# Plain scatters for the first 72 expert tiles of a decoder layer, adding scatters for the last 56

## What was changed

The first 72 tiles scatter without adding to a new array `slots`, where each pair of token and pick has a row of its own, so no such scatter waits for another, only for the one eight tiles back (its semaphore). The row numbers that the router sends along are now those of `slots`; a tile from 72 on subtracts an offset to get the token's row in `parts`. The last 56 tiles add to three arrays in turn. From tile 84 on SyncE loads `slots` in 24 pieces of 512 KB (two picks of a chunk of tokens each), and VectorE adds each piece to the sum in two instructions, between its work on the tiles. The closed first array, its load and its addition are gone. While the 24 row scatters go out, two output scatters follow each of the last 12 row scatters instead of one. The zero fill of self-attention has 48 pieces of 256 KB for `slots` more and 17 of 128 KB for `parts` fewer.

```diff
-LANES = 4
+LANES = 3
+PLAIN = 72
+SLOT_ROWS = PLAIN * P
...
+                    elif s < LANES * (1 + TILES) + TOP_K * TILES // 2:
+                        n = SLOT_ROWS + 2 * P * (s - LANES * (1 + TILES))
+                        sp.dma_start(slots[n:n + 2 * P, :].rearrange("(n p) d -> p n d", p=P),
+                                     blank[:, 0:D].unsqueeze(1).to_broadcast([P, 2, D])).then_inc(filled, 16)
...
-    CLOSED = 104
-    LANE_OF = [t % LANES if t < CLOSED else 1 + (t - CLOSED) % (LANES - 1) for t in range(N_TILES)]
...
-    FIRST_LANE_AT = {112: 0, 115: 1, 118: 2, 121: 3}
+    SLOT_RING = 4
+    SLOT_LOADS = [(c, k) for c in range(TILES // CHUNK) for k in range(0, TOP_K, 2)]
+    SLOTS_FROM = PLAIN + 12
+    SLOT_LOAD_AT = [SLOTS_FROM + 9 * n // 5 for n in range(len(SLOT_LOADS))]
+    SLOT_ADD_AT = [t - 2 for t in SLOT_LOAD_AT]
...
-                if t in FIRST_LANE_AT:
...
+                if t == SLOTS_FROM:
+                    for n in range(PLAIN - SCATTERS, PLAIN):
+                        tile_landed(sp, n)
+                for n, (c, k) in enumerate(SLOT_LOADS):
+                    if SLOT_LOAD_AT[n] == t:
+                        if n >= SLOT_RING:
+                            sp.wait_ge(slot_added, n - SLOT_RING + 1)
+                        sp.dma_start(slot_part[:, n % SLOT_RING, :, :],
+                                     slot_rows[:, k:k + 2, c * CHUNK * D:(c + 1) * CHUNK * D]
+                                     ).then_inc(parts_in[n % SLOT_RING], 16)
...
         def send_tile(pool, t):
-            if BEFORE_IN_LANE[t] is not None:
-                tile_landed(pool, BEFORE_IN_LANE[t])
+            if t >= PLAIN + LANES:
+                tile_landed(pool, t - LANES)
+            elif t >= SCATTERS:
+                tile_landed(pool, t - SCATTERS)
             pool.wait_ge(own_ready, t + 1)
             pool.wait_ge(y_ready, t + 1)
+            if t < PLAIN:
+                pool.indirect_dma_start(
+                    out=slots, out_offset=bass.IndirectOffsetOnAxis(ap=dest[:, t:t + 1], axis=0),
+                    in_=y[t % Y_RING][:], in_offset=None).then_inc(y_sent[t % SCATTERS], 16)
+                return
             pool.indirect_dma_start(
-                out=parts[LANE_OF[t]], out_offset=bass.IndirectOffsetOnAxis(ap=dest[:, t:t + 1], axis=0),
+                out=parts[t % LANES], out_offset=bass.IndirectOffsetOnAxis(ap=dest[:, t:t + 1], axis=0),
                 in_=y[t % Y_RING][:], in_offset=None, compute_op=ALU.add).then_inc(y_sent[t % SCATTERS], 16)
...
                 if n >= ALONE:
-                    send_tile(pool, n - ALONE)
+                    for tile in range(2 * (n - ALONE), 2 * (n - ALONE) + 2):
+                        send_tile(pool, tile)
...
+                if t >= PLAIN:
+                    slot_no = xs[:, i:i + 2, D + 2 * TOP_K:]
+                    dve.tensor_tensor(slot_no, slot_no, slot_base[:].unsqueeze(1).to_broadcast([P, 2, TOP_K]),
+                                      ALU.subtract)
...
+            def add_slots(n):
+                c, i = SLOT_LOADS[n][0], n % SLOT_RING
+                dve.wait_ge(parts_in[i], 16 * (n // SLOT_RING + 1))
+                chain.then_wait(dve.tensor_tensor(tokens(c), tokens(c), slot_part[:, i, 0, :], ALU.add))
+                chain.then_wait(dve.tensor_tensor(tokens(c), tokens(c), slot_part[:, i, 1, :], ALU.add))
+                dve.nop().then_inc(slot_added, 1)
...
+                if t == SLOT_ADD_AT[0]:
+                    dve.wait_ge(acc_in, 16 * LAST)
+                for n in range(len(SLOT_LOADS)):
+                    if SLOT_ADD_AT[n] == t:
+                        add_slots(n)
...
-            for b in range(B):
-                held = own_x[:] if b == LAST else acc[:, TT * b:TT * (b + 1), :]
-                last = dve.tensor_tensor(held, held, first_lane[:, TT * b:TT * (b + 1), :], ALU.add)
```

More of the change, by code:

```diff
@@ L104, in layernorm, with self_attention @@
     return last
-def self_attention(nc, held, x, wq, wk, wv, wo, bo, bias_rev, ext_scratch, x1, rows, parts):
+def self_attention(nc, held, x, wq, wk, wv, wo, bo, bias_rev, ext_scratch, x1, rows, parts, slots):
     STEPS = PAIRS * TT
@@ L318, in run_sync @@
             sp.wait_ge(x1_out, 16 * B)
-            sp.wait_ge(filled, 16 * (STEPS * B + 1 + LANES * (1 + TILES)))
+            sp.wait_ge(filled, 16 * (STEPS * B + 1 + LANES * (1 + TILES) + TOP_K * TILES // 2))
         def run_gpsimd(pool):
@@ L1026, in route_consts @@
                 numbered(trash_at, [[P * TOP_K, ROUTED * TT], [P, TOP_K]], TRASH, 1)
-                numbered(meta[:, :, 2, :], [[1, ROUTED * TT], [0, TOP_K]], SPARE, TILES)
+                numbered(meta[:, :, 2, :], [[1, ROUTED * TT], [B * T, TOP_K]], SLOT_ROWS, TILES)
                 pool.nop().then_inc(route_const, 1)
@@ L1705, in cross_attention, with experts @@
                 first_norm, Kept(x_sb, cls, bias_row, router_in, through, stored, sent_ready))
-def experts(nc, held, kept, sent, x2, gate_up_p, down_p, rows, parts, picked, out):
+def experts(nc, held, kept, sent, x2, gate_up_p, down_p, rows, parts, slots, picked, out):
     SENTINELS = 2
@@ L1749, in experts @@
     CHUNK = 2
-    CLOSED = 104
-    LANE_OF = [t % LANES if t < CLOSED else 1 + (t - CLOSED) % (LANES - 1) for t in range(N_TILES)]
-    BEFORE_IN_LANE = [max((n for n in range(t) if LANE_OF[n] == LANE_OF[t]), default=None) for t in range(N_TILES)]
-    LAST_IN_FIRST = max(t for t in range(N_TILES) if LANE_OF[t] == 0)
-    FIRST_LANE_AT = {112: 0, 115: 1, 118: 2, 121: 3}
+    SLOT_RING = 4
[3 more added lines that the diff above has]
+    SLOT_ADD_AT = [t - 2 for t in SLOT_LOAD_AT]
     SUMS_PE = [1, 4]
@@ L1783, in experts @@
         first_row = sb("first_row", [P, 2])
-        skip("end_consts", 2432)
+        slot_base = sb("slot_base", [P, TOP_K])
+        skip("end_consts", 2400)
         skip("x")
@@ L1822, in experts @@
         steer = sb("steer", [1, 2 * N_TILES], I32)
-        first_lane = sb("first_lane", [P, TILES, D])
+        slot_part = sb("slot_part", [P, SLOT_RING, 2, CHUNK * D])
         skip("to_send")
@@ L1843, in experts @@
         acc_in = sem("acc_in")
-        lane_in = sem("lane_in")
+        slot_added = sem("slot_added")
         w_in = sem("w_in")
@@ L1887, in part @@
         def part(c, lane, n=1):
-            at = (c * (LANES - 1) + lane - 1) * CHUNK * D
+            at = (c * LANES + lane) * CHUNK * D
             return w_all[:, at:at + n * CHUNK * D]
@@ L1899, in parts_landed @@
         def parts_landed(eng, c):
-            eng.wait_ge(parts_in[c], 16 * (LANES - 1))
+            eng.wait_ge(parts_in[c], 16 * (LANES + len(SLOT_LOADS[c::SLOT_RING] if c < SLOT_RING else ())))
+        slot_rows = slots[SLOT_ROWS:, :].rearrange("(k p t) d -> p k (t d)", k=TOP_K, p=P)
         def lane_rows(lane):
@@ L1938, in run_sync @@
             for c in range(TILES // CHUNK):
-                for lane in range(1, LANES):
+                for lane in range(LANES):
                     sp.dma_start(part(c, lane), lane_rows(lane)[:, c * CHUNK * D:(c + 1) * CHUNK * D]
@@ L1972, in more_consts @@
             numbered(trash_at[:], [[P * TOP_K, TT], [P, TOP_K]], TRASH + TT * LAST * TOP_K * P, 1)
-            numbered(spare_no[:], [[1, TT], [0, TOP_K]], SPARE + TT * LAST, TILES)
+            numbered(spare_no[:], [[1, TT], [B * T, TOP_K]], SLOT_ROWS + TT * LAST, TILES)
+            numbered(slot_base[:], [[B * T, TOP_K]], SLOT_ROWS - SPARE, 0)
             numbered(tile_no[:], [[0, 1]], 0, 1)
-            numbered(spare_at[:], [[0, N_TILES]], 0, 1)
+            numbered(spare_at[:, 0:PLAIN], [[P, PLAIN]], 0, 1)
+            numbered(spare_at[:, PLAIN:], [[0, N_TILES - PLAIN]], 0, 1)
             chain.then_wait(pool.tensor_scalar(is_late[:], tile_no[:], float(EARLY), None, ALU.is_ge))
@@ L2042, in run_gpsimd @@
                 if n >= ALONE:
-                    send_tile(pool, n - ALONE)
-            for t in range(TT * TOP_K - ALONE, N_TILES):
-                send_tile(pool, t)
+                    for tile in range(2 * (n - ALONE), 2 * (n - ALONE) + 2):
+                        send_tile(pool, tile)
+            for tile in range(2 * (TT * TOP_K - ALONE), N_TILES):
+                send_tile(pool, tile)
         def run_tensor(pe):
@@ L2140, in run_tensor @@
                     pe.wait_ge(out_ready, SUM_ORDER.index(SUMS_PE[n - 2]) + 1)
-                for lane in range(1, LANES):
+                for lane in range(LANES):
                     last = pe.matmul(banks[:, n % 2, 0:CHUNK * D], ident[:], part(c, lane),
-                                     start=(lane == 1), stop=(lane == LANES - 1))
+                                     start=(lane == 0), stop=(lane == LANES - 1))
                 last.then_inc(sum_psum, 1)
@@ L2331, in run_vector @@
                                                 op0=ALU.mult, op1=ALU.add)
-            chain.then_wait(last)
-            dve.wait_ge(acc_in, 16 * LAST)
-            dve.wait_ge(lane_in, 16 * B)
```

(18 more changed lines are left out.)

## The computation

```python
logits = x @ classifier_weight.T
scores = softmax(logits)
_, topk_idx = top_k(scores + bias, 6)
w_full = zeros((T, 40)).at[arange(T)[:, None], topk_idx].add(take(scores, topk_idx) * 2.5)
out = x * w_full[:, 32:].sum(-1, keepdims=True)
for e in range(32):
    gate, up = split(x @ Wgu[e].T, 2)
    out = out + w_full[:, e][:, None] * (silu(gate) * up @ Wd[e].T)
x = x + out.reshape(x.shape)          # x here: the layer's running value; the experts read its layernorm
```

## Baseline

| | before |
|---|---|
| median of 3 runs | 1419.43 us (1419.26 to 1422.08) |
| the profiled execution's own time / its span | 1421.16 us / 1419.4 us |
| busy in the span: PE, DVE, ACT, POOL | 1232.5, 707.8, 872.1, 781.5 us |
| output scatters (POOL): count, busy, start of the first and last | 128, 200.6 us, 1131.6 and 1389.1 us |
| DMA: HBM read, written | 66.81 MB, 118.51 MB |

### Profiler output for the unedited kernel

The page is one execution under the profiler, slowest core; times in us unless marked ns, Lnnn a source line. Parts: engine busy times, 40 slices in busy tenths (PEclk is TensorE's granted clock), DMA queues, the critical chain, the costliest instruction groups (busy, mean ns, idle before and its releaser), DMA issues.

```text
span 1419.4 us, 27726 instructions
## 1 busy us (share of the span) xinstructions
PE 1232.5 (87%) x8682; PEld 744.2 (52%) x8682; DVE 707.8 (50%) x2326; ACT 872.1 (61%) x1693; POOL 781.5 (55%) x810
## 2 busy tenths in 40 slices
PE   6999999999999868999999999997985589989282
PEld 4666766776775644433433343332324478877270
DVE  6675566476556475531362136253512456555164
ACT  5666456456556256689679967996891257766150
POOL 2776576566557124552266045514457478888871
PEclk9999999999999988999999999998997789999695
DMA  7976566355457210000110010105327379998788
GB/s 247 340 246 218 177 226 231 138 183 182 149 174 234 73 40 25 24 16 17 38 33 23 2 45 3 33 20 190 156 81 287 100 148 159 171 175 150 127 146 252
DMA packets 156290, 187.18 MB, mean 132 GB/s; under 512 B 12368, under 2 KB 145632, under 8 KB 155504
## 3 DMA queue, kind: packets, MB, share of 16 engines
q1 hardware_dynamic: 133104, 155.10, 33.9%
q0 software_dynamic: 23040, 30.26, 12.2%
HBM read 66.81 MB, written 118.51 MB: 131 GB/s over the span
## 4 chain that ended last, share of the span: by engine, by line
PE 55%; issue 11%; ACT 11%; DVE 8%; POOL 6%; DMA 5%; another core or an unknown queue 2%; SPq 1%; ACTq 0%; POOLq 0%; DVEq 0%
PE sa_pf L348 10%; ACT xa_probs L1390 7%; PE xa_banks L1229 7%; PE xa_banks L1244 6%; PE sa_po L423 5%; PE sa_ps L397 5%; PE xa_banks L1112 4%; PE sa_ptr L408 4%; PE sa_pf L381 4%; PE mo_banks L2111 3%; DMA parts<-mo_y,mo_dest 3%; DMA mo_xs<-rows 2%; POOL rows L1034 2%; POOL parts L2028 1%
## 5 line engine op out<-in xcount | busy, mean ns | idle before, releaser
L1390 ACT ACTIVATE xa_probs<-xa_banks 128x1024 f32<-128x1024 f32 (+1 forms) x416 | 402.6, 1045 | 96.0 <-PE xa_banks L1229 86.7
L335 POOL TENSOR_SCALAR sa_probs<-sa_probs,sa_recip 128x128 f32<-128x128 f32 (+3 forms) x256 | 275.5, 1090 | 175.9 <-DVE sa_recip L586 175.7
L466 ACT ACTIVATE sa_probs<-sa_probs,sa_neg_max 128x128 f32<-128x128 f32 (+3 forms) x256 | 141.9, 555 | 148.1 <-DVE sa_neg_max L523 148.0
L1244 PE MATMUL xa_banks<-xa_probs,xa_v_one 128*17 128x512 f32 (+1 forms) x1664 | 220.5, 602 | 6.9 <-ACT xa_q_aug L1336 4.6
L2028 POOL DMA_INDIRECT parts<-mo_y,mo_dest x128 | 200.6, 1567 | 44.6 <-issue 26.2
L1229 PE MATMUL xa_banks<-xa_q_aug,xa_k_aug 32*128 32x512 f32 (+1 forms) x1664 | 154.4, 445 | 25.4 <-ACT xa_probs L1390 11.2
L2111 PE MATMUL mo_banks<-mo_xs_t,mo_gu 128*128 128x128 f32 x1024 | 139.1, 280 | 10.4 <-issue 8.7
L523 DVE CUSTOM_DVE_ANT_0 sa_probs<-sa_ps,sa_toeplitz 128x128 f32<-128x128 f32 (+3 forms) x256 | 115.5, 487 | 38.2 <-PE sa_ps L397 35.4
L2111 PEld LDWEIGHTS mo_banks<-mo_xs_t,mo_gu 128*128 128x128 f32 x1024 | 128.0, 196 | 11.7 <-issue 11.6
L1229 PEld LDWEIGHTS xa_banks<-xa_q_aug,xa_k_aug 32*128 32x128 f32 (+1 forms) x1664 | 62.1, 181 | 119.7 <-ACT xa_probs L1390 79.3
L2168 ACT ACTIVATE mo_gu<-mo_w_all 128x512 f32 x128 | 80.7, 630 | 56.7 <-issue 48.3
(11 more groups left out here) (327 smaller groups left out, 2217.4 us busy)
## 6 DMA issues: line engine op xcount, KB each, us to landing
rows<-sa_blank SPq DMA_DIRECT2D x128, 548.0 KB, 3.6
mo_xs<-rows SPq DMA_DIRECT2D x128, 137.0 KB
parts<-sa_blank SPq DMA_DIRECT2D x68, 128.0 KB, 3.9
xa_raw<-in_ctx_t SPq DMA_DIRECT2D x24, 256.0 KB, 2.8
mo_w_all<-parts SPq DMA_DIRECT2D x24, 256.0 KB, 6.4
mo_w_all<-in_gate_up_p SPq DMA_DIRECT2D x2, 2816.0 KB
sa_toeplitz<-extended_bias SPq DMA_DIRECT2D x8, 512.0 KB, 7.7
mo_w_all<-in_down_p SPq DMA_DIRECT2D x2, 2048.0 KB
```

What stands on the lines that cost most here:

```text
L335: pool.tensor_scalar(probs[:, t % SLOTS, 0:w], probs[:, t % SLOTS, 0:w], recip[:, col:col + 1], None, ALU.mult).then_inc(probs_ready, 1)
L466: act.activation(probs[:, t % SLOTS, 0:w], probs[:, t % SLOTS, 0:w], ACT.Exp, bias=neg_max[:, i:i + 1], scale=-1.0, accum_out=sums[:, i:i ...
L1244: last = pe.matmul(banks[32 * i:32 * i + XD + 1, 6 + group % 2, :], v_one[b % 2][0:m, c, 4 * g + i, :], probs[0:m, (2 * j + i // 2) % RING ...
L1390: act.activation(probs[0:m, n % RING, :, :], banks[0:m, 2 * (n % 3):2 * (n % 3) + 2, :], ACT.Exp).then_inc(probs_ready, 1)
```

## Measured

Run time went up by 0.95%.

The changed kernel takes 1433.99 us (median of 10 runs, 1429.4 to 1436.12) where the one before takes 1419.66 us beside it: a ratio of 1.0095, 95% interval 1.008 to 1.0109. It is slower by about 14 us, and 38 us above the forecast. The profiled execution took 1436.24 us, its span 1434.5 us.

What follows compares the result with a forecast made beforehand. TensorE was to bound the first 72 tiles (to 1247 us), GpSimd's adding scatters the last 56 (to 1349 us at best): 1419.4 - 40 + 15 (slot loads) + 2 (VectorE's additions), about 1396 us, range 1378 to 1412 us.

Steps and rivals of the forecast that it cites:

- The cost of a plain scatter: Expert stage, GpSimd: a scatter that doesn't add takes 0.979 us, about 1.23 us from one issue to the next.
- The step that failed: First 72 tiles: TensorE bounds them, about ten tiles along at 1150 us and reaching tile 72 near 1247 us.
- TensorE's pace itself: Expert stage: TensorE alone could do a tile in 1.56 us, from 154 matmuls in 20 us at 12 a tile.
- The late part: Last 56 tiles, adding: end at 1349 us at best; slot loads beside them add some 15 us, VectorE's additions at most 2.
- GpSimd's own 102: Last 56 tiles: GpSimd's adding scatters at 1.82 us a tile, from TensorE's tile 72 near 1247 us to 1349 us.
- The side sum for VectorE: Late tiles: 48 additions of 0.69 us, 33 us beside some 0.95 us a tile, near 1.85 us a tile.
- The way to slower that was named: Last 56 tiles: slot loads raise an add's landing to 7.14 us, 2.9 us a tile, end near 1440 us; slower 0.08.

## Afterwards

### Why the prediction was wrong

- **The cost of a plain scatter was right.** It was put at 0.98 us of GpSimd and 1.23 us from one to the next; 0.962 and 1.27 us were measured.
- **The step that failed: that TensorE, freed of GpSimd, would go through the first 72 tiles at the pace of its best stretch, and the 72nd scatter start near 1247 us.** It started at 1278.0 us, 31 us later, almost where it had been (1281.0 us). The forecast took all engines but GpSimd to be untouched by what GpSimd issues. Plain scatters issued every 1.27 us made the other engines stop for 2 to 4 us at a time with their inputs ready. With the same scatters in adding form, one each 1.86 us, TensorE reached tile 72 19 us earlier, at 139.2 instead of 158.2 us after the first of the late row scatters. Fills on GpSimd that only set plain scatters further apart moved tile 28 from 79.6 us (1.27 us apart) to 68.4 (1.57 us) and 58.3 us (1.78 us). So by this comparison about 19 of the missing 31 us are these stops (158.2 less 139.2). No run separates the other 12, but two terms are seen that the forecast put at nothing. The 72nd scatter came 5.6 us behind TensorE's start of tile 72. And the rows of tile 40 are loaded only when the last row scatter has landed; with two output scatters behind each of the last 12, that one started at 1188.1 us instead of 1168.0, and where the scatters were 1.78 us apart and the stops gone, TensorE waited 10.1 us for it. TensorE's pace itself was put right at 1.56 us a tile: with the scatters 1.78 us apart it took 1.55 us a tile from tile 12 to 28, and again from 40 to 72.
- **The trace before had a sign of it that was not read.** While 13 row scatters went out at 1.27 us each, from 1115 to 1131 us, TensorE needed 37 us for its first 12 tiles, and ScalarE sat idle 16 us in four gaps that no visible instruction ended. Where adding and row scatters alternated afterwards, TensorE came near its full pace: 143 matmuls from 1150 to 1170 us, 154 in its best 20 us. Two of the row scatters, the four gaps and that stretch in the trace before:

```profile
1117.62 0.96 POOL L2039 DMA_INDIRECT rows<-mo_packed,mo_place_i  x1 [0.30 <-issue]
1118.88 0.96 POOL L2039 DMA_INDIRECT rows<-mo_packed,mo_place_i  x1 [0.30 <-issue]
```

```profile
1120.59 0.28 ACT L2183 ACTIVATE mo_silu<-mo_banks 128x128 f32<-128x128 f32 x1 [3.04 <-remote]
...
1124.17 0.38 ACT L2161 ACTIVATE mo_xs_t<-mo_banks 128x256 f32<-128x256 f32 x1 [2.30 <-remote]
1131.21 0.28 ACT L2183 ACTIVATE mo_silu<-mo_banks 128x128 f32<-128x128 f32 x1 [6.66 <-remote]
...
1136.86 0.39 ACT L2161 ACTIVATE mo_xs_t<-mo_banks 128x256 f32<-128x256 f32 x1 [4.09 <-remote]
```

```profile
1150.00:1170.00 20.00, 18.82 (x143) 16.71 (x142) 11.86 (x48) 12.64 (x34) 16.04 (x13) 1.00 0.82 174
```

- **The late part: right cause, size too small.** The loads beside the last 56 tiles were charged 15 us on top of GpSimd's own 102, the additions 2 us: 119 us. It took 126.5 us, 18.4 more than in the kernel before (108.1). With loads and additions left out it took 107.8 us, with the loads alone 122.1 us. The loads cost 14.3 us, as charged; what was mis-sized is the ground that they stand on, 1.93 us a tile in the kernel before over these tiles and not 1.82. The last 4 us (126.5 less 122.1) are the additions or spread; the runs with additions have 120.6 to 126.5 us. The side sum for VectorE, 33 us of additions beside 0.95 us a tile as "near 1.85 us a tile", does not come out: over the some 43 tiles that have them it gives 1.72 us. Nothing in the forecast time goes by it but the 2 us.
- **The way to slower that was named holds in kind, not in size.** It had each add wait for the one three tiles back, at 2.9 us a tile if the loads delayed its landing, and 1440 us. GpSimd did wait for such adds, 15.0 us in all where it had been 2.8, but a tile took 2.26 us (126.5 / 56). That its 1440 us lies near the measured 1434 is luck: it was reached with a first part that ends at 1247 us, and that part ended 31 us later.
- **The main cause of the measured outcome:** the 24 slot loads, 12.6 MB, beside DMA engines that were already 0.94 busy without them (1.10 with them), cost about 14 of the 18 us lost late, and the faster scatters, which were to pay for them, brought only 3 us, since they were issued so close that they stopped the engines that feed them. With loads and additions left out the kernel takes 1.0017 times as long as before (0.9994 to 1.0039): no gain to set against the loads.

The DMA engines are shared between GpSimd's scatters and SyncE's loads. The Trainium skill says so on its page "DMA: Bandwidth & Descriptors", section "Issuing engines are not separate DMA queues": transfers run on the same 16 engines and interleave, whichever engine started them. The trace agrees: with the loads from SyncE GpSimd waited 16.8 us for adds under way, without them 0.4 us, and the share rose from 0.94 to 1.10. Whether the engines or the memory behind them held the adds up, no run tells apart.

What exactly in the chip holds the engines up while plain scatters go out close together is open. It isn't the DMA engines' mean share (0.47 in the stretch with the stops, 0.81 in the same stretch with adding scatters and no stops), and in the stop shown no load of instructions is seen: from 1146 to 1154 us only the queues of GpSimd's and SyncE's transfers moved packets. All runs of five or six scatters at 1.27 us in the changed kernel have row scatters among them; from 1192 to 1278 us, where only output scatters went out, no more than two steps of 1.27 us followed each other, and ScalarE's gaps stayed at 2.3 us or less. Whether a long run of output scatters alone does the same is therefore not shown. The same page, section "SWDGE vs HWDGE vs iDMA", says that a packet of a DMA that GpSimd issues takes preferably up to 4096 B. The trace agrees for the plain output scatters: the software queue moved the same 30.26 MB in 16,128 packets instead of 23,040, 96 fewer for each tile that no longer adds, which is 32 packets of 4,096 B where the adds have 128 of 1,024 B. The row scatters' packets, of 4,384 B, are a little over it. The packets alone don't make the stops, since the same ones 1.78 us apart made none; whether their size has a part in them wasn't tried.

### What to carry to other kernels

Before an engine's work is made cheaper, look in the trace for a stretch in which that cheaper instruction already runs back to back, and see what the other engines do there. Freed time is worth the next bound, and a new order of issue can make that bound: ask what waits for the instruction that now goes out later (here the last row scatter, 20 us later, and TensorE's wait of 10.1 us for tile 40). Work that is moved from an add in DRAM to a load and an add in SBUF pays for its bytes where the DMA engines are fullest: charge it there from the tiles' own pace in that stretch.

### What the hardware showed unexpectedly

- Plain indirect scatters of 128 rows that GpSimd issues 1.27 us apart, five or more in a row and row scatters among them, hold up ScalarE's starts by 2 to 4 us, and VectorE and TensorE with it; at 1.57 us apart they do so less, at 1.78 us not noticeably (TensorE starts tile 28 at 79.6, 68.4 and 58.3 us after the first late row scatter). Giving GpSimd 27.3 us more to do, in fills between its scatters, made the 72nd scatter 7.6 us earlier.
- After such a stop TensorE's granted clock is at its lower level for a while: 0.83 on average over 1160 to 1180 us, that is partly 1.2 and partly 2.4 GHz, where it is 1.00 with the scatters 1.57 or 1.78 us apart.
